# Latent attention: the look-back mask is added by VectorE into the probability tile, and the maximum is taken there

### Which function is being tuned?

```python
x = x + xattn(layernorm(x), ctx, mask)                 # 1
x = x + ffn(layernorm(x), ...)                         # 2: causal attention, experts
x = x + latent(layernorm(x), ctx, seg_id, ...)         # 3
x = x + mx_ffn(layernorm(x), ...)                      # 4

def latent(q, kv, seg_id, ...):
    ...
    scores = (einsum('bhqd,bkhd->bhqk', q_nope, k_nope) + einsum('bhqr,bkr->bhqk', q_rope, k_rope)) * scale
    good = (k_ids <= qs) & (k_ids >= qs - LOOKBACK)
    scores = where(good[:, None, :, :], scores, NEG)
    attn = softmax(scores, axis=-1)
    out = einsum('bhqk,bkhd->bqhd', attn, v)
    return out @ W_o
```

### What was edited?

Each score bank is closed by its last key product; the product of identity and mask is gone. VectorE adds the mask while it moves the scores from the bank into the probability tile, first for head 0 and then for head 1, and after that takes the two row maxima from the probability tile. ScalarE's exponentials work in place on that tile. The score bank is free for the next pair once it has been moved. In the first layer a semaphore used once is replaced by a link of an existing chain.

```diff
@@ phase_a
-                ve.tensor_reduce(valid[:], mask8[:].rearrange("p (b m) -> p b m", b=BATCHES), X_AXIS, ALU.max).then_inc(valid_done, 1)
-                ve.wait_ge(valid_done, 1)
+                link(ve.tensor_reduce(valid[:], mask8[:].rearrange("p (b m) -> p b m", b=BATCHES), X_AXIS, ALU.max))
@@ phase_latent_attention, pe_scores
                 if not known_before(it, i, 1):
-                    pe.wait_ge(exp_done, GROUP * (2 * S - 1 + h))
+                    pe.wait_ge(masked, 2 * S - 1 + h)
                 for b in range(GROUP):
...
-                    pe.matmul(sc_ps[h][:, c], q[:, i % 2, h, c], z.key[:, h, at], start=(b == 0), stop=False,
-                              skip_group_check=True)
-                pe.matmul(sc_ps[h][:].rearrange("p (b k) -> p b k", b=GROUP), e.ident_r[:],
-                          z.mask[:, ds(it * GROUP, GROUP)], start=False, stop=True, skip_group_check=True)\
-                    .then_inc(scores_done, 1)
+                    mm = pe.matmul(sc_ps[h][:, c], q[:, i % 2, h, c], z.key[:, h, at], start=(b == 0), stop=True,
+                                   skip_group_check=True)
+                mm.then_inc(scores_done, 1)
@@ act_exp
-                act.activation(prob[:, i % 2, h, b], sc_ps[h][:, b * P:(b + 1) * P], ACT.Exp, bias=nmax[:, i % 2, h, b:b + 1],
+                act.activation(prob[:, i % 2, h, b], prob[:, i % 2, h, b], ACT.Exp, bias=nmax[:, i % 2, h, b:b + 1],
@@ ve_pass
                 for h in range(2):
                     ve.wait_ge(scores_done, 2 * S + h + 1)
-                    ve.tensor_reduce(nmax[:, i % 2, h], by_batch(sc_ps[h][:]), X_AXIS, ALU.max, negate=True).then_inc(max_done, 1)
+                    if not known_before(it, i, AHEAD):
+                        ve.wait_ge(pT_done, 2 * (S - AHEAD) + h + 1)
+                    ve.tensor_tensor(prob[:, i % 2, h], by_batch(sc_ps[h][:]), z.mask[:, ds(it * GROUP, GROUP)].bitcast(F32),
+                                     ALU.add).then_inc(masked, 1)
+                for h in range(2):
+                    ve.wait_ge(masked, 2 * S + h + 1)
+                    ve.tensor_reduce(nmax[:, i % 2, h], prob[:, i % 2, h], X_AXIS, ALU.max, negate=True).then_inc(max_done, 1)
```

More of the change, by code:

```diff
@@ L106, in phase_a @@
         zeroed, ident_done, consts, bias_done, w_hi = (sem(n) for n in ("zeroed", "ident", "consts", "bias", "w_hi"))
-        chain, valid_done, ln_ready, ln_out, x_turned, lnT_out = (
-            sem(n) for n in ("chain", "valid_done", "ln_ready", "ln_out", "x_turned", "lnT_out"))
+        chain, ln_ready, ln_out, x_turned, lnT_out = (
+            sem(n) for n in ("chain", "ln_ready", "ln_out", "x_turned", "lnT_out"))
         scores_done, max_done, exp_done, pT_done, pT_out, av_done, x_added = (
@@ L1451, in phase_latent_attention @@
         rot_proj, rot_done, q_proj, cos_done, q_sum = (sem(n) for n in ("rot_proj", "rot_done", "q_proj", "cos_done", "q_sum"))
-        scores_done, max_done, exp_done, rec_done, norm_even, norm_odd = (
-            sem(n) for n in ("scores_done", "max_done", "exp_done", "rec_done", "norm_even", "norm_odd"))
+        scores_done, masked, max_done, exp_done, rec_done, norm_even, norm_odd = (
+            sem(n) for n in ("scores_done", "masked", "max_done", "exp_done", "rec_done", "norm_even", "norm_odd"))
         pT_done, pT_out, pv_done, c_hid, c_lod, wo_done, added, val_in = (
```

### Where does the old version spend its time?

One profiled execution on the slowest core, in us unless ns is written; L12 is line 12 of the kernel. 1 busy time (PEld: TensorE's weight loads), 2 busy tenths in 40 slices (PEclk: granted clock), 3 DMA queues, 4 the chain that ended last, 5 costly groups with the idle time before them and its releaser, 6 DMA issues. The chain is left out here.

```text
span 1721.3 us, 25758 instructions
## 1 busy us (share of the span) xinstructions
PE 1547.6 (90%) x9584; PEld 1337.3 (78%) x9584; DVE 884.2 (51%) x1621; ACT 640.3 (37%) x1869; POOL 646.6 (38%) x535
## 2 busy tenths in 40 slices
PE   2469999999999958999999999978899999858887
PEld 2359999989999957777777777765699999747777
DVE  6653334334336665333333333446566667468885
ACT  0334444434444432222222222215355555433332
POOL 4114431231235530263453627223344444224453
PEclk9679999999999976999999999988899999979999
DMA  5020100000000010001010100022000000000000
GB/s 201 1 103 1 74 26 26 1 26 26 1 1 1 2 54 1 1 22 33 2 52 0 53 0 0 0 80 95 1 1 2 1 0 1 1 1 10 13 13 16
DMA packets 13904, 40.49 MB, mean 24 GB/s; under 512 B 1648, under 2 KB 8112, under 8 KB 12144
## 3 DMA queue, kind: packets, MB, share of 16 engines
q1 hardware_dynamic: 12960, 36.43, 6.2%
q10 hardware_dynamic: 848, 2.76, 0.4%
HBM read 37.09 MB, written 2.10 MB: 23 GB/s over the span
## 5 line engine op out<-in xcount | busy, mean ns | idle before, releaser
L1035 POOL TENSOR_TENSOR in_lo<-inner,in_hi 128x512 fp32r<-128x512 f32 x100 | 128.3, 1283 | 297.2 <-ACT in_hi L994 297.2
L1018 DVE TENSOR_TENSOR gated<-m_bank,silu 128x512 f32<-128x512 f32 x100 | 69.1, 691 | 280.1 <-PE m_bank L796 278.8
L989 ACT ACTIVATE silu<-m_bank 128x512 f32<-128x512 f32 x100 | 59.7, 598 | 354.2 <-PE m_bank L796 354.2
L602 POOL TENSOR_TENSOR b_prob<-b_prob,b_rec 128x512 f32<-128x512 f32 x64 | 66.6, 1041 | 310.5 <-DVE b_rec L571 310.5
L794 PE MATMUL m_bank<-m_hT_hi,m_hi 128*128 128x512 f32 x400 | 157.6, 394 | 0.0
L795 PE MATMUL m_bank<-m_hT_lo,m_hi 128*128 128x512 f32 x400 | 157.0, 392 | 0.0
L796 PE MATMUL m_bank<-m_hT_hi,m_lo 128*128 128x512 f32 x400 | 156.5, 391 | 0.0
L516 ACT ACTIVATE b_prob<-b_prob,b_nmax 128x128 f32<-128x128 f32 x256 | 99.3, 389 | 87.1 <-DVE b_nmax L565 87.1
L1568 ACT ACTIVATE t_prob<-t_bank,t_nmax 128x128 f32<-128x128 f32 x256 | 90.3, 369 | 91.9 <-DVE t_nmax L1642 91.9
L794 PE MATMUL m_bank<-m_hi,in_hi 128*128 128x256 f32 x400 | 122.1, 305 | 0.2 <-POOL in_lo L1035 0.2
L796 PE MATMUL m_bank<-m_hi,in_lo 128*128 128x256 f32 x400 | 111.7, 279 | 0.0
(11 more groups left out here) (306 smaller groups left out, 4515.8 us busy)
## 6 DMA issues: line engine op xcount, KB each, us to landing
m_raw<-in_w_moe SPq DMA_DIRECT2D x20, 448.0 KB, 3.4
w_raw<-in_w_attn SPq DMA_DIRECT2D x6, 1024.0 KB, 5.1
fw_raw<-in_w_ffn SPq DMA_DIRECT2D x1, 3072.0 KB, 10.1
fw_raw<-in_w_moe SPq DMA_DIRECT2D x5, 448.0 KB, 9.4
X<-in_x SPq DMA_DIRECT2D x4, 512.0 KB, 13.4
fw_raw<-in_ctxT ACTq DMA_DIRECT2D x1, 2048.0 KB, 12.3
a_ctxn<-in_ctx SPq DMA_DIRECT2D x1, 2048.0 KB, 19.4
w_raw<-in_w_attn SPq DMA_DIRECT2D x1, 2048.0 KB, 17.1
```

Of the source, the lines that this page charges most:

```text
L602: pool.tensor_tensor(prob[:, h], prob[:, h], over_groups(rec[:, j % 2, h]), ALU.mult).then_inc(norm_done, 1)
L989: act.activation(silu[:, i % 2], g_ps[i % 2][:], ACT.Silu).then_inc(silu_done, 1)
L1018: ve.tensor_tensor(gated[:, par], u_ps[par][:], silu[:, par], ALU.mult).then_inc(gated_done, 1)
L1035: pool.tensor_tensor(in_lo[:, i % RING], inner[:, i % 2], in_hi[:, i % RING].bitcast(F32), ALU.subtract).then_inc(in_lod, 1)
```

### What were the times without the change?

| what | value |
|---|---|
| timed runs, median | 1713.67 us |
| profiled execution's own time | 1723.1 us |
| its span | 1721.3 us |
| whole span: TensorE busy | 1547.6 us (90%) |
| whole span: VectorE busy | 884.2 us (51%) |
| whole span: ScalarE busy | 640.3 us (37%) |
| latent stage, 1290 to 1362 us: TensorE busy, granted clock | 71.86 of 72 us, 1.00 |
| same stretch: VectorE, ScalarE, GpSimd busy | 46.28, 38.46, 31.04 us |

### What was expected?

TensorE's time looked like the bound, but its wait at head 1's transposes, behind exponentials and ScalarE's copy, was to decide: 1.37 us more a step, 31 steps, about 42 us, giving 1755 us, range 1740 to 1771.

### Did it help?

Slower: a run takes 3.4% more time than it did.

| | before | after |
|---|---|---|
| timed runs, median (lowest to highest) | 1715.83 us (1712.13 to 1725.53) | 1774.89 us (1768.48 to 1785.17) |
| ratio, with its 95% interval | | 1.0341 (1.0274 to 1.0407) |
| profiled execution's own time | 1723.1 us | 1773.71 us |
| latent stage, first to last copy of the values | 259.9 us | 312.5 us |

The change makes the kernel slower by 59 us (47 to 70 by the interval). It was forecast to be slower, but the time lies above the forecast range of 1740 to 1771.

What follows compares the result with a forecast made beforehand.

Steps and rivals of the forecast that it cites:

- The term of this wait: Latent stage, transposes of head 1: first exponential 1.17 us later, four exponentials 0.2 us slower, together 1.37 us more a step.
- 0.62 us a step turns into idle time: Latent stage, TensorE: removing both heads' products of identity and mask saves 0.62 us a step, ahead of the wait, gaining nothing.
- the other side: Latent stage: wait at the transposes absorbed, 32 x 0.62 = 20 us given back, 1694 us; faster by over 0.3%: chance 0.05.
- the two additions fit into VectorE's idle time: Latent stage, VectorE: the two mask additions themselves fit into its idle time of about a third.
- the sum: Latent stage: TensorE's work behind the transposes unchanged, so each step grows 1.37 us; 31 such steps give about 42 us.

### Why the direction was right and the range too low

- **The main cause of the measured time is the late first exponential, and it is shown.** The changed kernel's VectorE adds the mask to both heads before it takes a maximum. The first exponential starts 3.31 us into a step instead of 2.05 us. ScalarE's copy of the transposes of head 0 stands behind the exponentials, and TensorE's transposes of head 1 need that copy: they start at 5.58 us instead of 4.19 us. The usual step grew from 8.58 to 9.97 us, which is 1.39 us, or 43 us over 31 steps. With the copies put ahead of the exponentials and nothing else altered, the changed kernel took 1711.57 us instead of 1774.89.
- **The term of this wait was right.** The prediction took the time from the second addition to the first exponential from the causal attention, 1.32 us, and in the changed kernel it was 1.32 us. It forecast 1.37 us more a step (first exponential 1.17 us later, 0.2 for the slower ones) and 1.39 came (1.26 later, the rest 0.13). The small errors of the two parts nearly cancel.
- **The split of it.** With additions and maxima in turn for each head, a step took 9.20 us, so 0.77 of the 1.39 us is head 1's addition standing ahead of head 0's maximum. The other 0.62 us is head 0's own addition and the slower exponentials, less what the product taken out gave back.
- **The products taken out brought nothing, as forecast, but in two ways.** The prediction said that 0.62 us a step turns into idle time ahead of the wait. TensorE did wait 1.81 us in a step. The size was too large: the distance from the first key product to the transposes of head 0 shrank from 2.25 to 1.79 us, so the two products had taken 0.46 us. For the forecast this meant only that the second addition came 0.09 us later than reckoned; for the other side it meant a time of about 1699 us (32 x 0.46 = 15 us less) instead of 1694. What it did not see is that with the wait gone there is still no gain: with the copies first, the kernel without the two products took 1711.57 us and the one with them 1708.86 us. Even 1699 us was therefore out of reach by that road: the statement that the two additions fit into VectorE's idle time holds only while steps are long. At 8.2 to 8.4 us a step VectorE's rotary product and low half of the values come late, and TensorE waits for these. With the rotary product also moved ahead of the maxima the step was 8.25 us and the kernel took 1715.31 us; VectorE was busy for only 60 of 72 us there, so what fails is when its results come, not its free time.
- **The step that failed is the sum: it treated all that TensorE does behind the wait as unchanged, and so put its clock at nothing.** The forecast was 1755 us, 42 us over the old time, with a range up to 1771; measured were 1774.89. In 5 of 31 steps the granted clock fell to 0.50 right behind the wait and the step took about 11.5 us, together 7.7 us more (57.6 - 5 x 9.97). With most of TensorE's wait filled by repetitions of a product these steps were gone, the clock stayed at 1.00 between 1285 and 1501 us, the stage took 304.5 us instead of 312.5, and the kernel 1768.55 us, inside the range. The stage grew by 52.6 us: 43.1 for 31 usual steps, 7.7 for the clock in the five long ones, and 1.8 for the rest. Of that rest the first distance has 1.6, and it is the clock again: 10.18 us at 0.51, 8.58 us in the filled kernel.
- **What the miss of 20 us is made of.** The clock in the stage is 9.3 us of it. The kernel before came out 2.2 us above the three runs that the forecast started from, the usual step gave 1.1 us more than forecast, and about 1 us is rounding and the other ends of the stage. The remaining 6.5 us is the difference between the medians, 59.1 us, and the growth of the stage in the traces, 52.6 us. It stays open. In eight runs of the changed kernel the time follows the clock (0.948: 1768; 0.946: 1774; 0.941 to 0.942: 1775 to 1781; 0.939: 1785 us), the two traces are of runs at 0.946 and 0.948, and 32 later runs of the kernel before had 0.947 to 0.954. So further clock losses in runs that have no trace are likely; where in the kernel they lie was not seen.
- **Short idle times and the clock.** The Trainium skill, "TensorE: Matmul & The Clock Gate", section "A second HAM failure mode: psum-queue depth-cycling", tells of a kernel in which short idle times between groups of matmuls make the clock swing between its two levels. The traces here agree: with waits of 1.8 us in steps of 10 us the clock fell to 0.50 five times between 1250 and 1530 us, and with most of the wait filled not once there.

### What carries over to other kernels?

Where one engine is busy for 99.8% of a stage, taking work from it helps only if nothing else in its order waits longer for it; follow the operation that replaces the work to the next thing that engine waits for, here exponential, copy, transposes. When two units of work share the chain, finish the first before the second is started, and put short copies that another engine waits for ahead of long work that it does not need yet. Add to the sum of a new wait what TensorE's clock may lose behind it, and before work is moved onto an engine follow that engine's order through the step hoped for, not the present one: its free time alone does not say that its results come in time.

### What did the runs show of the hardware that was not expected?

- A wait of 1.81 us in each step of 9.97 us brought TensorE's granted clock down to 0.50 in some steps, though TensorE was busy for 80% of the time (58.58 of 73 us). In the kernel with most of the wait filled (waits of 0.46 us, 68.56 of 72 us busy) it did not fall before the last steps of the stage. In the kernel that finishes head 0 before head 1 (waits of 1.05 us, busy 62.09 of 72 us) it fell in four steps (11.83, 11.35, 9.99 and 10.12 us beside the usual 9.20).
- The step at which it fell moved from one execution to the next of the same program (the tenth or the eleventh distance).
- VectorE's normalisation of 128x512, from and to SBUF, took 0.69 us where GpSimd was idle beside it, and 1.08 us (before) or 1.54 us (changed kernel with the copies first), both medians, where one of GpSimd's operations was running when it began, nearly always a sum. What decides between the two can be read from the traces: in all 240 such cases of the eight traces the normalisation ended 0.55 us (0.547 to 0.556) after that operation of GpSimd did. So its length is what was left of GpSimd's operation, and 0.55 us. No run took GpSimd's operation away. The Trainium skill, "GPSIMD Engine Reference", section "1. Specifications", says that GpSimd shares its way into SBUF with VectorE and that the two contend when VectorE has two SBUF inputs; the step from 0.69 us to the other two agrees.

```profile
1338.78 1.27 POOL L1675 TENSOR_TENSOR t_q<-t_q,t_rot 64x512 f32<-64x512 f32 x1 [0.17 <-DVE t_q L1602]
...
1339.53 1.07 DVE L1617 TENSOR_TENSOR t_prob<-t_prob,t_rec 128x512 f32<-128x512 f32 x1
```

This pair is from the kernel before: the sum ends at 1340.05, the normalisation at 1340.60. The next two are from the changed kernel with the copies first, where the sum had more left: it ends at 1339.28, the normalisation at 1339.83. The last row has the shortest, median and longest in ns of that kernel.

```profile
1338.00 1.28 POOL L1678 TENSOR_TENSOR t_q<-t_q,t_rot 64x512 f32<-64x512 f32 x1
...
1338.38 1.45 DVE L1614 TENSOR_TENSOR t_prob<-t_prob,t_rec 128x512 f32<-128x512 f32 x1
...
L1614 DVE TENSOR_TENSOR t_prob<-t_prob,t_rec x32: 691/1540/1608, 1218.3 to 1481.8; 128x512 f32<-128x512 f32 x32
```

In VectorE's order the low half of the values stands right behind this normalisation, and in the kernel with the rotary product ahead of the maxima, where the normalisation took 1.53 us (median), TensorE waited for that low half. What the longer normalisation costs the kernel was not tried.
